# The first plain attention placed among the second group's expert units, in a two-layer transformer kernel

## The edit

The order: the slots of period -2 join the prepared ones, now 120. In group 1's units nothing but sums stands up to unit 2, and from slot n = 3 on 11 or 12 slots follow each unit's work, so that a period takes two units. All eight exponentials of period -2 (slots 0 to 7) fall into the batch behind n = 11, with the hidden values of the last unit ahead of them and its outputs behind them. Group 0's sums go two entries to a unit, group 1's sums begin in period -1 and go one entry to two slots.

The signals: the hidden matmuls run by halves (k outside, tile j inside); each half is signalled, rectified and handed on by itself.

The rest: the memsets of layer 1's constants move from period -6 into layer 0 (step 16); the first loads of group 1 are issued before the last store of group 0; the waits for the last stores and the memset of the values v_e move from period -2 to period -1; tiles that the attention experts use lie where the experts' buffers were, the others elsewhere; scores take both of their banks up to period -1.

```
                 yield "experts", 0, n
-            prepared = [("attention", r, i) for r in range(FIRST_PERIOD, FIRST_SCORES) for i in range(SLOTS)]
+            prepared = [("attention", r, i) for r in range(FIRST_PERIOD, FIRST_SCORES + 1) for i in range(SLOTS)]
+            alone = SLOTS * (FIRST_SCORES - FIRST_PERIOD) - 1, SLOTS * (FIRST_SCORES - FIRST_PERIOD) + PLAIN_SLOTS
             summed = list(sums_of(0))
             done = 0
             for n in range(-1, UNITS + 1):
                 yield "experts", 1, n
-                yield from summed[3 * (n + 1):3 * (n + 2)]
-                upto = len(prepared) * max(n, 0) // UNITS
+                yield from summed[2 * (n + 1):2 * (n + 2)]
+                upto = (len(prepared) - 1) * max(n - 2, 0) // (UNITS - 2)
+                if alone[0] < upto < alone[1]:
+                    upto = alone[1]
                 yield from prepared[done:upto]
                 done = upto
+            yield from prepared[done:]
             rest = sums_of(1)
-            for r in range(FIRST_SCORES, B + 2):
+            for r in range(FIRST_SCORES + 1, B + 2):
                 for i in range(SLOTS):
                     yield "attention", r, i
-                    if i % 3 == 2:
+                    if i % 2:
                         yield from itertools.islice(rest, 1)
...
+                def constants_of_layer1():
+                    pool.memset(route[:], 1.0)
+                    pool.memset(routeT16[:].bitcast(F32), 0.0)
+                    pool.memset(tri[:], 0.0).then_inc(pool1_ready, 1)
+                    pool.memset(q_split[:].bitcast(F32), 0.0)
+                    pool.memset(k_split[:].bitcast(F32), 0.0).then_inc(pool1_ready, 1)
+                    pool.memset(v_l[:], 0.0).then_inc(pool1_ready, 1)
+                    pool.wait_ge(pool1_ready, 3)
+                    for e in range(1, E1):
+                        pool.memset(tri[:, e, 0:e], 1.0)
+                    pool.memset(k_split[:, :, :, SHIFT_L:SHIFT_L + 1], 1.0)
+                    for g in range(G):
+                        lo = PACK * (g % 2)
+                        last = pool.memset(v_l[:, :, :, J * g:J * (g + 1), lo:lo + HD], 1.0)
+                    last.then_inc(pool1_ready, 1)
+                    pool.wait_ge(pool1_ready, 4)
+
                 def slot(u):
                     if u == -60:
                         routing_constants()
+                    if u == STEPS:
+                        constants_of_layer1()
...
-                            act.wait_ge(ex.hidden_ps, q - 1)
+                            act.wait_ge(ex.hidden_ps, HB * (q - 1))
                         act.copy(tokensT[:, q % 2], tokens_bank).then_inc(ex.tokens_ready, 1)
                     if 0 <= n < UNITS:
                         q = UNITS * g + n
-                        act.wait_ge(ex.hidden_ps, q + 1)
                         if q > 1:
                             act.wait_ge(ex.out_ps, q - 1)
-                        for j in range(PAIR):
-                            for k in range(HB):
+                        for k in range(HB):
+                            act.wait_ge(ex.hidden_ps, HB * q + k + 1)
+                            for j in range(PAIR):
                                 at = slice(j * TILE, (j + 1) * TILE)
                                 b1 = expert_w[:, q % 3, j, 2 * HB * P + k:2 * HB * P + k + 1]
                                 last = act.activation(h_moe[:, q % 2, k, at], hidden_bank[:, k, at], ACT.Relu, bias=b1)
-                        last.then_inc(ex.hidden_ready, 1)
+                            last.then_inc(ex.hidden_ready, 1)
...
-                        pe.wait_ge(ex.hidden_ready, q + 1)
+                        pe.wait_ge(ex.hidden_ready, HB * (q + 1))
...
-                        for k in range(HB):
-                            take(k, ex.hidden_ready, q + 1)
                         pe.wait_ge(ex.tokens_ready, q + 1)
                         pe.wait_ge(ex.weights_loaded[q % 3], DMA * PAIR * (q // 3 + 1))
-                        for j in range(PAIR):
-                            at = slice(j * TILE, (j + 1) * TILE)
-                            for k in range(HB):
+                        for k in range(HB):
+                            take(k, ex.hidden_ready, HB * q + k + 1)
+                            for j in range(PAIR):
+                                at = slice(j * TILE, (j + 1) * TILE)
                                 last = pe.matmul(hidden_bank[:, k, at], expert_w[:, q % 3, j, k * P:(k + 1) * P],
                                                  tokensT[:, q % 2, at], start=True, stop=True)
-                        last.then_inc(ex.hidden_ps, 1)
+                            last.then_inc(ex.hidden_ps, 1)
...
+                def first_loads(g):
+                    sp.wait_ge(z.table_ready, g + 1)
+                    sp.wait_ge(z.scattered[g], DMA * 2 * CT * GROUP_CHUNKS)
+                    for n in range(2):
+                        load_tokens(g, n)
+                        load_weights(g, n)
...
-                    if n == -1:
+                    if (g, n) == (0, -1):
                         sp.wait_ge(z.filled, DMA * FILLS * GROUPS)
-                        sp.wait_ge(z.table_ready, g + 1)
-                        sp.wait_ge(z.scattered[g], DMA * 2 * CT * GROUP_CHUNKS)
-                        for ahead in range(2):
-                            load_tokens(g, ahead)
-                            load_weights(g, ahead)
+                        first_loads(g)
                     if 0 <= n < UNITS - 2:
                         load_tokens(g, n + 2)
                     if n >= 1:
                         store_outputs(g, n - 1)
                     if 0 <= n < UNITS - 2:
                         load_weights(g, n + 2)
+                    if n == UNITS - 1 and g + 1 < GROUPS:
+                        first_loads(g + 1)
...
-            q32 = sb2("q32", [P, 2, CHOICES, S])
...
+            probs = sb2("probs", [P, PROBS, 2, 2 * S])
+
+            q32 = sb2("q32", [P, 2, CHOICES, S])
...
-                        pool.memset(route[:], 1.0)
-                        pool.memset(routeT16[:].bitcast(F32), 0.0)
...
-                    if (r, i) == (FIRST_SCORES, 0):
+                    if (r, i) == (FIRST_SCORES + 1, 0):
                         for n in range(2):
                             pool.wait_ge(ex.stored[n], DMA * PAIR * UNITS)
                         pool.memset(v_e[:], 1.0).then_inc(values_ready, 1)
...
-                    if (r, i) == (FIRST_SCORES + 1, 0):
+                    if (r, i) == (FIRST_SCORES + 1, 4):
                         act.wait_ge(values_ready, 1)
...
-                        take(i % 2, kind.probs_ready, kind.pairs * b + p + 1)
+                        take(2 * (i % 2), kind.probs_ready, kind.pairs * b + p + 1)
+                        if r <= FIRST_SCORES + 1:
+                            take(2 * (i % 2) + 1, kind.probs_ready, kind.pairs * b + p + 1)
```

More of the change, by code:

```diff
@@ L1038, in program @@
             member = sb2("member", [P, T, E1])
+            probs = sb2("probs", [P, PROBS, 2, 2 * S])
+            q32 = sb2("q32", [P, 2, CHOICES, S])
+            k32 = sb2("k32", [P, 2, CHOICES, S])
+            q_high = sb2("q_high", [P, 2, G, CHOICES, S], F16)
+            k_high = sb2("k_high", [P, 2, G, CHOICES, S], F16)
+            q_low = sb2("q_low", [P, 2, G, CHOICES, S], F16)
+            k_low = sb2("k_low", [P, 2, G, CHOICES, S], F16)
             v_e = sb2("v_e", [P, 2, T, H, ROW + 2 * HD])
-            probs = sb2("probs", [P, PROBS, 2, 2 * S])
             o_e = sb2("o_e", [P, CHOICES, G, S])
@@ L1211, in slot @@
                     if (r, i) == (FIRST_PERIOD, 0):
-                        pool.memset(route[:], 1.0)
-                        pool.memset(routeT16[:].bitcast(F32), 0.0)
-                        pool.memset(tri[:], 0.0).then_inc(pool1_ready, 1)
-                        pool.memset(q_split[:].bitcast(F32), 0.0)
-                        pool.memset(k_split[:].bitcast(F32), 0.0).then_inc(pool1_ready, 1)
-                        pool.memset(v_l[:], 0.0).then_inc(pool1_ready, 1)
-                        pool.wait_ge(pool1_ready, 3)
-                        for e in range(1, E1):
-                            pool.memset(tri[:, e, 0:e], 1.0)
-                        pool.memset(k_split[:, :, :, SHIFT_L:SHIFT_L + 1], 1.0)
-                        for g in range(G):
-                            lo = PACK * (g % 2)
-                            last = pool.memset(v_l[:, :, :, J * g:J * (g + 1), lo:lo + HD], 1.0)
-                        last.then_inc(pool1_ready, 1)
-                        pool.wait_ge(pool1_ready, 4)
                         pool.wait_ge(loaded1, DMA * len(loads1))
```

7 lines of the change are left out of this document (1 added, 6 removed).

## What the kernel has to compute

```
x = layernorm(x + L0_attn(x))     # linear recurrence over tokens, gate, squared MLP
x = layernorm(x + L0_ffn(x))      # 8 experts, top 2 of each token, 128 -> 256 -> 128, relu
x = layernorm(x + L1_attn(x))     # "plain" attention: 16 heads of 8, rms-normed q and k
x = layernorm(x + L1_ffn(x))      # 4 attention experts, top 2 of each token, over the batch
```

## Baseline

| what | value |
|---|---|
| runs, median (lowest to highest) | 1467.17 us (1462.34 to 1467.27) |
| profiled execution, its own time | 1468.78 us |
| its span, first to last instruction | 1467.0 us |
| TensorE / VectorE / ScalarE / GpSimd busy | 82% / 65% / 50% / 46% of the span |
| mean granted TensorE clock | 0.887 of full speed |

### Profiler output for the unedited kernel

How to read it: one execution, slowest core, us unless ns; L and a number is a source line. 1 busy time by engine, 2 the same in 40 slices (tenths; PEclk the granted TensorE clock), 3 DMA queues, 4 the chain that set the end, 5 groups by cost and what they waited for, 6 DMA issues and landing times.

```text
span 1467.0 us, 30546 instructions
## 1 busy us (share of the span) xinstructions
PE 1202.9 (82%) x11648; PEld 727.4 (50%) x11648; DVE 946.5 (65%) x2273; ACT 732.3 (50%) x1244; POOL 670.1 (46%) x1058
## 2 busy tenths in 40 slices
PE   5877785767658889899998889989999888898982
PEld 2554674655224345455554545455555555455552
DVE  4788341445368877777777767777677767755620
ACT  3654332234333566565666656666566565563440
POOL 3367333743467245364453635446354342433412
PEclk7998798788575889999999999999999999998986
DMA  9800465642110001101011010201101011011011
GB/s 340 336 23 33 137 197 160 183 144 76 27 27 23 10 2 40 32 14 40 7 44 32 14 36 10 44 15 32 34 12 44 3 43 32 14 44 32 6 36 38
DMA packets 69928, 88.50 MB, mean 60 GB/s; under 512 B 22510, under 2 KB 54424, under 8 KB 66200
## 3 DMA queue, kind: packets, MB, share of 16 engines
q1 hardware_dynamic: 65688, 78.16, 18.7%
q0 software_dynamic: 4096, 8.40, 2.0%
HBM read 53.08 MB, written 32.24 MB: 58 GB/s over the span
## 4 chain that ended last, share of the span: by engine, by line
PE 42%; DVE 26%; POOL 7%; SPq 7%; ACT 7%; issue 6%; DMA 4%; DVEq 0%; ACTq 0%; POOLq 0%
PE ps L1644 19%; DVE mneg_e L1467 8%; PE ps L1722 7%; PE ps L837 4%; PE ps L1745 3%; PE ps L933 3%; SPq L1101 3%; DVE mneg_l L1467 3%; POOL gathered L541 2%; SPq L1097 2%; PE ps L946 2%; DMA sums_l<-o_l 1%; SPq L1119 1%; POOL q_low L1184 1%; PE ps L1841 1%
## 5 line engine op out<-in xcount | busy, mean ns | idle before, releaser
L1310 ACT ACTIVATE probs<-ps 128x1024 f32<-128x1024 f32 x384 | 389.8, 1024 | 245.3 <-PE ps L1644 243.5
L1467 DVE TENSOR_REDUCE mneg_e<-ps 128x2 f32<-128x512 f32 x512 | 336.9, 685 | 60.7 <-PE ps L1644 58.0
L1644 PE MATMUL ps<-k_high,q_high 32*128 32x256 f16 x1024 | 163.7, 284 | 49.0 <-DVE mneg_e L1467 37.9
L1467 DVE TENSOR_REDUCE mneg_l<-ps 128x2 f32<-128x512 f32 x256 | 167.4, 682 | 46.9 <-PE ps L1644 45.6
L1644 PE MATMUL ps<-q_high,k_high 32*128 32x256 f16 x1024 | 141.8, 277 | 3.6 <-ACT probs L1310 3.5
L1722 PE MATMUL ps<-probs,v_e 128*32 128x256 f32 x2048 | 138.2, 388 | 6.8 <-ACT v_e L1335 4.7
L1644 PE MATMUL ps<-q_low,k_high 32*128 32x256 f16 x1024 | 140.9, 274 | 0.0
L1644 PE MATMUL ps<-q_high,k_low 32*128 32x256 f16 x1024 | 139.8, 272 | 0.0
L1263 POOL TENSOR_TENSOR on_e<-o_e,on_e 128x512 f32<-128x512 f32 x64 | 80.7, 1274 | 65.9 <-DMA on_e<-scratch_e 65.9
L1644 PE MATMUL ps<-kT,qT 32*128 32x256 f16 x512 | 74.7, 281 | 34.0 <-DVE mneg_e L1467 17.0
L1644 PEld LDWEIGHTS ps<-k_high,q_high 32*128 32x128 f16 x1024 | 54.4, 93 | 94.3 <-DVE mneg_e L1467 61.3
(11 more groups left out here) (239 smaller groups left out, 2494.9 us busy)
## 6 DMA issues: line engine op xcount, KB each, us to landing
by_expert<-expert_w SPq DMA_DIRECT2D x12, 1536.0 KB, 14.3
on_e<-scratch_e SPq DMA_DIRECT2D x64, 256.0 KB, 4.9
expert_w<-in_expert_w SPq DMA_DIRECT2D x48, 321.0 KB, 3.5
tokens<-by_expert SPq DMA_DIRECT2D x48, 128.0 KB, 2.6
by_expert<-y_tokens SPq DMA_DIRECT2D x48, 128.0 KB, 1.9
on_l<-scratch_l SPq DMA_DIRECT2D x128, 32.0 KB, 1.9
sums_l<-o_l SPq DMA_DIRECT2D x128, 2.0 KB
q_high<-shiftT_e SPq DMA_DIRECT2D x128, 2.0 KB
```

Source lines behind the costliest of these rows:

```text
L1310: act.activation(probs[:, probs_slot(r, i)].rearrange("p j s -> p (j s)"), s_banks(i).rearrange("p j s -> p (j s)"), ACT.Exp, scale=0.5 if ...
L1467: v.tensor_reduce(to, tiles(max_bank(k)), axis=AX, op=ALU.max, negate=True).then_inc(kind.max_used, 1)
L1644: return pe.matmul(o, l, r, start=start, stop=stop)
```

## Timing with the edit

New time over old: 0.9923, so faster.

The changed kernel took 1461.41 us (median of 20 runs, 1447.24 to 1470.04) against 1469.67 us before (20 runs); the ratio is 0.9923, 95% interval 0.9900 to 0.9946. So 0.77% is won, about 11 us (the medians differ by 8.3); 17 were forecast (1450 against 1467.2). The time lies inside the range of 1431 to 1470. The profiled execution took 1462.08 us, its span 1460.3.

A forecast was written before the change was run, and what follows sets the result against it. Between 220 and about 560 us, group 0's tail, its sums, layer 1's constants and serial period -2 set the time. 1468.8 - 25.2 + 0.7 + 7 = 1451.3, given as 1450 us against the median; range 1431 to 1470.

The forecast's parts named there:

- the period that the forecast called serial: Period -2, first plain attention: stays a serial stretch, only the last unit's outputs (3.59 us) hidden; 43.4 us instead of 46.1.
- the 25 us up to period -1: Gain up to the start of period -1: it starts at 387.6, 25.2 us earlier; bounds 8 and 44.
- Group 0's end: Tail of group 0: half signals shorten five turns by 0.78 us; last outputs at 242 instead of 246, bounds 0 and 8.
- Constants in layer 0: Layer 1's memsets on GpSimd in layer 0: 5.0 us, mostly met by idle time; cost 0.7, or 5 without cover.
- Start of the gathers: GpSimd after group 0: the last store loses part of its 4 us to the loads; gathering starts at 248.2.
- unit 6's outputs: Group 1's units: after gathers, roots and period -5's exposed root, these are added at 300.4 against 322.31, 22 us won.
- To period -1: From unit 6's outputs to period -1: 87.2 us instead of 90.5, from periods -4 (16.6), -3 (27) and -2 (43.4).
- Sums of group 1: Sums moved from period -2 into -1 and 0: 7 us paid back, 4.4 VectorE and 2.5 gathers; bounds nothing and 23.
- the first: Units from unit 7 on: low granted clock, outputs 3.59 us instead of 2.02, costing 17 us; 1467 us; chance 0.18.
- The second: Period -2 does hide: its first eleven slots, 18.8 us, run under the units' waits; 1431 us; chance 0.14.
- The third: Periods -1 and 0: GpSimd's queue becomes the bound, roundings wait for gathers, 40 us; 1482 us, slower; chance 0.13.

The follow-up runs named there:

- The experiment: Changed kernel with group 1's first loads issued behind group 0's last store, as before the change; ratio to the kernel before 0.9937.
- period -2 apart: Changed kernel with period -2's 24 slots in one piece behind all of group 1's units instead of among them; ratio to the kernel before 0.9964.
- the kernel with every third slot: Changed kernel with one entry of group 1's sums after every third slot instead of every second; median 1453.11 us, ratio to the kernel before 0.9894.

## Afterwards

### Why the prediction was right, and where it was wrong

The range and the sign were right, and the period that the forecast called serial is serial. But the gain came from another part than forecast. Of the 25 us up to period -1 the forecast gave 4 to the halves. By the ratios the halves alone win as much as the whole change (0.9922 against 0.9923), and the rest without the halves wins nothing (1.0026). Nor do the parts add up: all but the order gives 0.9987, 9 us more than the halves alone, and of these only the 4 of layer 0's memsets are explained. So the hit is in part luck; the range also held the time of an unchanged kernel, 1467.2. Of its steps:

**Group 0's end: right mechanism, mis-sized.** I counted five turns of 0.78, 4 us. Each turn lost 0.72, but the ten turns all count, also those among layer 0: y moved 8.1 us between the changed kernel with and without halves, and in the kernel before the group's first to last outputs took 7.2 us less. That is the upper bound (0 to 8), and the wrong end was chosen.

**Constants in layer 0: wrong.** "2 us late, met by later idle. I take 0.7" with 5 as the dearest case. It was 4.1 (m), and 7 us in two other executions. I had looked at GpSimd's queue alone. The rows after show whom the memsets hit: VectorE's four norms (96.09, 5.95 us) and the small step behind (98.18, 3.86 us) both end at 102.04, and the memset of v_l ends at 101.96. The same two rows before, on VectorE:

```profile
96.11 2.17 DVE L747 TENSOR_SCALAR x_all<-tmp,mv,rstd 128x128 f32<-128x128 f32 x4
...
98.20 0.15 DVE L765 TENSOR_TENSOR st<-st 128x4 f32<-128x4 f32 x1
```

There GpSimd's product ended at 98.20 and nothing followed. At y, which the forecast put at 242 by the halves alone, without the 0.7, these two errors, about 4 us each way, cancel, and 242.2 came out: luck.

**Start of the gathers: wrong.** "The last store gives back part of its 4 us to the loads": it gave back all and more, 9.6 us from y to g instead of 4.0, and g is 3.6 us behind the 248.2 taken. That is the miss up to unit 6's outputs, 303.4 against 300.4 forecast. From the first gather to the end of the last it took 44.2 us, as forecast, and from there to the outputs 7.4, where the forecast reckons 8.0 (the two parts that it names, 4.5 and 1.2, give 5.7). The experiment shows that the loads' place cost about 1 us at period -1, since the early units come out even.

**To period -1: nearly right.** From unit 6's outputs 89.1 us against 87.2 (before 90.5; the forecast's three terms add up to 87.0). The root of period -4 is exposed, as forecast:

```profile
320.51 1.20 DVE L1610 TENSOR_TENSOR qkv<-qkv,rqk 128x512 f32<-128x512 f32 x1 [4.54 <-POOL rqk L1234]
```

Wait and product make 5.7 us, 5.1 forecast. Period -4 took 18.3 us to unit 8's outputs (16.6 forecast), period -3 28.6 to the first scores of period -2 (27), and period -2 42.3 (43.4). Period -2 hides only the last outputs, about 4 us (period -2 apart).

**Sums of group 1: right size, ground in part wrong.** I took 7; the means say 5.9 from s and 8.4 from the transfer, each uncertain by 2 or 3 us as the executions scatter. But I placed it in period 0 and in GpSimd's queue, and held period -1's VectorE to be level. VectorE from period -1's transfer to period 0's, before, the adds and what the projections of queries waited for:

```profile
L820 DVE SCALAR_TENSOR_TENSOR x_all<-gathered,shares,x_all 128x128 f32<-128x128 f32 x16 | 6.3, 394 | 0.3
L1522 DVE SCALAR_TENSOR_TENSOR q<-ps,bq,pick 128x256 f32<-128x256 f32 x9 | 4.0, 479 | 3.0 <-PE ps L1644 2.5 <-POOL q_low L1184 0.4
```

And after:

```profile
L844 DVE SCALAR_TENSOR_TENSOR x_all<-gathered,shares,x_all 128x128 f32<-128x128 f32 x24 | 10.7, 446 | 0.5
...
L1536 DVE SCALAR_TENSOR_TENSOR q<-ps,bq,pick 128x256 f32<-128x256 f32 x8 | 3.5, 477 | 3.1 <-POOL q_low L1213 2.9 <-PE ps L1658 0.2
```

Three chunks instead of two: this stretch grew by 7.5 us (72.8 against 65.3), the next by 2.9. TensorE's waits for VectorE's maxima in it grew from 8.8 to 14.3 us, which the forecast did not have. VectorE's own wait for GpSimd's rounding of the queries (q_low) grew by 2.5, as much as the pair of gathers that the forecast put on the path. Which of the two engines sets the price is not shown: from s to the end VectorE is busy 3.5 us longer than before and GpSimd 14.3, and no run moved the one without the other.

**The rivals.** The sign of the first came: slow outputs in units 7 to 10 (3.74, 3.33, 3.00 and 3.62 us), at a granted clock of 0.75 from 303.4 to 350.2 us; the first and the last of them on TensorE:

```profile
306.21 3.74 PE L957 MATMUL ps<-expert_w,h_moe 128*128 128x128 f32 x16 [0.45 <-ACT h_moe L652]
...
343.81 3.62 PE L957 MATMUL ps<-expert_w,h_moe 128*128 128x128 f32 x16
```

Its price, 17 us, did not: the stretch behind unit 6 is 1.9 us over the forecast. From 303.4 to 350.2 TensorE stood idle 11.8 of 46.8 us; that the longer matmuls went into such waits is likely and not shown. The second is ruled out by period -2 apart. The third, GpSimd's queue as the bound, did not show its sign, a distance over 150 us between the transfers of periods -1 and 1 (139.5), and the gathers did not become dearer: in period -1 (392.5 to 452 us, by line) they take 985 ns, 1013 in the earlier trace rows.

```profile
L565 POOL DMA_INDIRECT gathered<-by_expert,places x22 | 21.7, 985 | 5.4 <-issue 5.3
```

So, taken out of the changed kernel one at a time, about 8 of the 20 us won up to period -1 are the halves and 10.6 the order; the other edits are about level there, 4.1 lost in layer 0 among them. Of the order's gain 7.4 are given back. Shares depend on what else is there: the halves alone, in the kernel before, win 17.7 us up to s (about 3 of them by the clock in layer 0).

### What to carry to other kernels

Before moving work out of a slack stretch to shorten it, ask which engines do that work and how full they are where it lands: here 10.6 us were won ahead of period -1 and 7.4 paid back behind it. And in a chain of short dependent steps, signalling each half as it is done can win more than a new order: here the halves alone won as much as the whole change. Count every turn of the chain, also those among other work. Take each part out, and also put it in alone: the two need not give the same share.

### What was not expected of the hardware

Some VectorE instructions did not end before the GpSimd memsets beside them. In the kernel with every third slot GpSimd's product starts 1.05 us behind VectorE's norms (0.82 in the changed kernel), when they are all but done, and the memsets follow it. VectorE there:

```profile
96.62 1.11 DVE L771 TENSOR_SCALAR x_all<-tmp,mv,rstd 128x128 f32<-128x128 f32 x4
97.64 1.30 DVE L789 TENSOR_TENSOR st<-st 128x4 f32<-128x4 f32 x1
...
101.39 1.35 DVE L802 CAST places<-place 128x8 int32<-128x8 f32 x1
```

GpSimd there:

```profile
97.67 1.26 POOL L539 TENSOR_TENSOR x_all<-x_sb,x_all 128x512 f32<-128x512 f32 x1
...
100.06 2.65 POOL L512 MEMSET v_l<- 128x3072 f32 x1
```

The norms now take 1.11 us, the small step ends at 98.94 with GpSimd's product (98.93), and a cast of 8 columns, 0.17 us otherwise, takes 1.35 and ends at 102.74 with the memset (102.71). In between other VectorE instructions ran freely, so it is a matter of kind and moment: the same memsets cost 4.1 us in four executions, 7 in two, and in two others no more than m varies without them (17.3 and 18.5 in the two executions of before). The Trainium skill (SBUF — State Buffer, section "SBUF: two separate sides") says that GpSimd and certain VectorE instructions share a pair of ports as an exclusive lock, and that whoever starts first keeps it for its whole instruction. The ends above agree with it. That the lock is the cause is read from these coincidences; no run here took the port away by itself.
